# A fused state-space, attention and ternary-FFN layer: one block for three phases, and the work around the phase borders in a new order

## The chip, the cores and the metric

The kernel runs on the eight cores of one Trainium2 chip, two of the sixteen channels on each core. A core has TensorE (PE, matmuls and transposes), VectorE (DVE), ScalarE (ACT), GpSimd (POOL) and SyncE (SP), which here only issues transfers. Every engine works through its own list of instructions in order, and the engines wait for each other through semaphores. The metric is the device time of one execution, which is that of the slowest core, in microseconds (us).

## The reference, cut to what matters

```python
h = tok(x, log_dt, log_w_real, w_imag)        # state-space kernel, (16 channels, 512, 256) -> tokens x 512
# attention
Xn = (h - mean) * rsqrt(var + 1e-5) * ln_w + ln_b
Q, K, V = split(Xn @ W_in)                    # 16 heads of 32; Q and K rotated
ctx = softmax(Q K^T / sqrt(32)) @ V
a = ctx @ W_out + h
h = layernorm(h + a)
# feed-forward with ternary weights
def linear_bit(x, w, g):
    xn = g * (x * rsqrt(mean(x * x) + 1e-8))
    scale = 127 / clip(max|xn|, 1e-4)
    xq = clip(round(xn * scale), -128, 127) / scale
    s = mean|w|
    wq = round(tanh(w / (s + 1e-8))) * arctanh(s)
    return xq @ wq.T
f = linear_bit(silu(linear_bit(h, w1, g1)) * linear_bit(h, w2, g2), w3, g3)
h = layernorm(h + f)
```

A channel is 256 tokens of width 512, which a core holds as two tiles of 128 tokens. The hidden width of the feed-forward network (FFN) is 2048.

## The kernel before, in words

`program` calls three functions one after the other, and each opens a block of its own (`with nc.Block() as block`), in which every engine gets one function with its instructions in the order in which they are written. At the end of a block all five engines meet in a barrier: the first instruction of an engine in the next block is an UNCONDITIONAL_BRANCH that waits for it. There is no scheduler; the order is written out by hand.

**`s4d_phase`** makes the state-space output in eight steps (`for k in range(STEPS)`). In each step VectorE and GpSimd build small factors, ScalarE copies their first parts, and TensorE multiplies them with 64 small matmuls (L639) whose last raises `s_mm`. SyncE meanwhile streams the first FFN weight W1 through two chunk buffers (L146), of which ScalarE takes the sum of absolute values, and then loads it again in four quarters into `slot` (L138, `weights.load(sp, 0, i)`), as soon as the low halves of the attention weights that lie there are done (`attn.lo`). From the sum comes `w_inv` (`weights.invert`, L183), the factor of the tanh. Behind the last step TensorE makes the query of the first tile (`EARLY_Q`, twelve matmuls, L351 to L354), and VectorE takes the last tokens out of PSUM (L885) and normalises them into `xh` (L1766).

**`attention_phase`** has an opening (iteration c = -1, for channel 0's projections), and the iterations c = 0, 1 and 2. In the opening TensorE makes E1 (the key of tile 0: the products are E0 to E3), transposes the second tile of x (F1, L387), and makes E2 and E3. All of these and later transposes pass two PSUM banks in turn, the ring: `uses` lists the order, which gives each use a bank, and `ring_full` and `ring_free` are its semaphores. ScalarE copies the transposed x into `xT_hi` (L393), VectorE takes the rest into `xT_lo` (L398), scales the products into `qk` (L415) and rotates them (L1050 to L1054). ScalarE splits them into halves of 16 bits (L1346, L1351) and copies the transposed heads out (L1363). Among this stand the weights' steps: `squash` is ScalarE's tanh of a quarter (L188), `round` VectorE's rounding of it (L195), which frees the quarter of `slot` for the next weight, `sum_abs` (L161) the sum.

Iteration c = 1 is channel 1's attention: eight times scores and their maxima (L1239, L1496), the maxima put into `QT` (L1529), scores again (L1300), exponentials (L1391), and for each of four groups of heads the product with V (`context`, L1279, L1284), the division on VectorE (`context_out`, L1507, L1509), the high half on ScalarE (`ctx_high`, L1396) and the low half on GpSimd (`context_low`, L1099). A group's PSUM bank and its half of `cf` are those of the group two before. In the same iteration channel 0 becomes the FFN's first input: `SecondNorm` normalises it (L1812 on GpSimd, L1817 on VectorE), `first_gains` multiplies it by the two gains (L1642), `largest` takes the maximum (L1697) and the mean square, `power` its inverse root (L1649, GpSimd), `scales` and `factor` the scales (L1708 to L1718), `quantise` the rounding on ScalarE (L1686); TensorE transposes the result (`front.inputs`, L1662) and ScalarE copies it out (`inputs_out`, L1691).

GpSimd also has `Arctanh`, for each of the three weights one number in every partition: `start`, three times `halve` (fifteen instructions each, L1848 to L1864) and `series` (L1869 to L1875), every instruction waiting for the one before.

**`ffn_phase`** works on four token tiles T = 0 to 3, each in four chunks of 512 hidden columns: products (L2016), silu (L2055), value (L2138), third gain on GpSimd (L1959), square (L2046), maxima (L2102), the quantisation (L2036), transposes (L1994), the last product (L2005) and the norm (L2107). In tile 0, VectorE's queue has channel 1's residual and statistics, then the first value, then channel 1's normalisation (L1817), then everything else; GpSimd's has the rest of the third arctanh, channel 1's inverse deviation (L1812), then the gains.

## Time and profile before

| | us |
|---|---|
| median of three runs (lowest, highest) | 272.08 (271.93 to 274.97) |
| the profiled execution, its own time | 273.21 |
| its span, slowest core (core 1) | 271.4 |
| spans of the eight cores | 265.3 to 271.4 |

| engine, core 1 | busy us | share of the span | instructions |
|---|---|---|---|
| TensorE | 185.4 | 68% | 2062 |
| VectorE | 216.7 | 80% | 368 |
| ScalarE | 184.2 | 68% | 260 |
| GpSimd | 183.0 | 67% | 329 |

No engine is busy all the time. Which one is waited for changes from place to place, so the shares say little on what a moved instruction is worth, and the rows of the places themselves are read below. A row of a timeline has the start in us, the duration in us (of the whole group if an "x" count stands behind it), the engine, the line, the operation with what it writes and reads, and in brackets the time that the engine sat idle before it and what ended that.

### The profile page before, as it was taken

What the parts mean: (1) busy time and instruction counts of PE and PEld (TensorE: products, weight loads), DVE (VectorE), ACT (ScalarE), POOL (GpSimd) and SP (SyncE); (2) the same over time, 40 slices, a digit from 0 to 9 for tenths busy, and PEclk for the clock granted to TensorE, in tenths of its full rate; (3) what the DMA queues carried; (4) which work ended last, traced back from release to release, by engine and by line L of the source; (5) the groups of instructions that cost most, each with busy time, mean ns of one, the idle gap of its engine ahead of it and who ended that gap; (6) DMA issues with size and microseconds to landing.
All of it is one profiled execution on the core that took longest, in us unless ns stands there. A gap on an engine that the chain in (4) does not pass through costs nothing. (4 is left out here: it accounts for less than half of the span.)

```text
span 271.4 us, 5445 instructions; the slowest of 8 cores (265.3 to 271.4 us)
## 1 busy us (share of the span) xinstructions
PE 185.4 (68%) x2062; PEld 98.5 (36%) x2062; DVE 216.7 (80%) x368; ACT 184.2 (68%) x260; POOL 183.0 (67%) x329
## 2 busy tenths in 40 slices
PE   0198139453534979869948999539578867979881
PEld 0143107332423325445413655315234324444440
DVE  4799997996892785888896957999478879798983
ACT  2797677589772287976956669277456599787730
POOL 3688997999992118676759987678853686673600
PEclk9998657799575779999995699956979999999998
DMA  6997431723697077400006576000000000000011
GB/s 117 306 343 253 179 137 47 144 92 77 118 303 275 10 219 267 156 2 0 0 2 217 144 261 222 10 0 2 1 2 0 0 1 2 0 13 30 0 52 66
DMA packets 8666, 27.62 MB, mean 102 GB/s; under 512 B 1712, under 2 KB 1712, under 8 KB 7472
## 3 DMA queue, kind: packets, MB, share of 16 engines
q1 hardware_dynamic: 8640, 27.27, 32.1%
q8 instruction: 16, 0.26, 0.4%
q14 instruction: 10, 0.08, 0.1%
HBM read 23.86 MB, written 1.05 MB: 92 GB/s over the span
## 5 line engine op out<-in xcount | busy, mean ns | idle before, releaser
L188 ACT ACTIVATE slot<-slot,w_inv 128x2048 f32<-128x2048 f32 x12 | 23.5, 1995 | 17.4 <-DVE w_inv L183 9.1
L2016 PE MATMUL ps<-w,wi_hi 128*128 128x512 f16 x128 | 29.2, 379 | 4.1 <-ACT f_gate L2055 1.3
L639 PE MATMUL ps<-w 128*32 128x32 f32 x512 | 13.9, 227 | 23.2 <-DVE w L903 8.6
L1959 POOL TENSOR_TENSOR f_u3b<-f_vb,wi_hi 128x512 f32<-128x512 f32 x15 | 19.2, 1290 | 9.7 <-ACT f_q3b L2036 5.2
L639 PEld LDWEIGHTS ps<-w 128*32 128x32 f32 x512 | 12.5, 139 | 27.2 <-DVE w L903 16.1
L351 PE MATMUL ps<-wi_hi,xT_hi 128*128 128x512 f16 x48 | 19.7, 411 | 2.3 <-DVE xT_lo L398 2.0
L352 PE MATMUL ps<-wi_lo,xT_hi 128*128 128x512 f16 x48 | 19.9, 414 | 0.0
L1391 ACT ACTIVATE PT<-ps 128x1024 f32<-128x1024 f32 x16 | 15.5, 1021 | 6.4 <-PE ps L1300 6.4
L2016 PEld LDWEIGHTS ps<-w,wi_hi 128*128 128x128 f16 x128 | 12.0, 98 | 19.7 <-ACT wi_hi L1691 2.7
L1496 DVE TENSOR_REDUCE mneg<-ps 128x4 f16<-128x1024 f32 x16 | 18.8, 1213 | 0.2 <-PE ps L1239 0.2
L1507 DVE RECIPROCAL cf<-ps 128x256 f32<-128x256 f32 x8 | 14.0, 1752 | 4.3 <-PE ps L1289 2.3
L263 PE MATMUL ps<-slot,lnb_b 128*128 128x512 f32 x24 | 13.0, 705 | 5.1 <-DMA slot<-L_attn_W_in 5.1
L797 POOL TENSOR_TENSOR w<-ga,f_re 128x768 f32<-128x768 f32 x8 | 15.5, 1932 | 0.8 <-DVE ga L531 0.7
L1107 POOL TENSOR_TENSOR w_chunk<-PT 128x512 f32<-128x512 f32 x8 | 13.5, 1712 | 3.3 <-ACT PT L1391 3.3
L1300 PE MATMUL ps<-QT,KT 112*128 112x256 f16 x64 | 11.7, 336 | 5.7 <-ACT PT L1391 4.0
L1279 PE MATMUL ps<-PT,V 128*32 128x256 f32 x128 | 12.0, 509 | 4.3 <-DVE cf L1509 4.3
L2055 ACT ACTIVATE f_gate<-ps,f_d 128x512 f32<-128x512 f32 x16 | 10.8, 678 | 4.1 <-PE ps L2016 4.1
L354 PE MATMUL ps<-wi_hi,xT_lo 128*128 128x512 f16 x48 | 13.5, 407 | 0.0
L1239 PE MATMUL ps<-KT,QT 96*128 96x256 f16 x64 | 9.0, 273 | 5.8 <-DVE mneg L1496 5.4
L195 DVE TENSOR_SCALAR w<-slot 128x2048 f16<-128x2048 f32 x8 | 12.8, 1618 | 0.1
L2138 DVE TENSOR_TENSOR f_vb<-ps,f_gate 128x512 f32<-128x512 f32 x16 | 10.9, 684 | 1.9 <-ACT f_gate L2055 0.8
L607 PE MATMUL ps<-ga,mats 128*128 128x512 f32 x8 | 6.0, 841 | 9.1 <-DVE ga L531 7.0
(310 smaller groups left out, 627.4 us busy)
## 6 DMA issues: line engine op xcount, KB each, us to landing
slot<-L_ffn_w SPq DMA_DIRECT2D x12, 1024.0 KB, 6.9
w_chunk<-L_ffn_w SPq DMA_DIRECT2D x8, 512.0 KB, 5.6
slot<-L_attn_W_in SPq DMA_DIRECT2D x4, 768.0 KB, 10.9
f_re<-w SPq DMA_DIRECT2D x4, 288.0 KB, 2.5
f_im<-w SPq DMA_DIRECT2D x4, 288.0 KB, 2.9
slot<-L_attn_W_out SPq DMA_DIRECT2D x1, 1024.0 KB, 15.9
wi_hi<-L_ffn_g SPq DMA_DIRECT2D x1, 1024.0 KB, 6.9
out<-X SPq DMA_DIRECT2D x4, 256.0 KB, 2.0
```

What stands on the lines that cost most here:

```text
L188: act.activation(self.piece(i), self.piece(i), ACT.Tanh, scale=self.inv[:, w:w + 1]).then_inc(self.squashed, 1)
L351: pe.matmul(out, ah(k), bh(k), start=(k == 0), stop=False)
L352: pe.matmul(out, ah(k), bl(k), start=False, stop=False)
L354: ins = pe.matmul(out, al(k), bh(k), start=False, stop=(k == KD - 1))
L639: ins = pe.matmul(ps[QUADRANT * e:QUADRANT * (e + 1), bank, col + lo:col + NY * NB], r1[:, b, hh].rearrange("p u v -> p (u v)"), src[:, hh ...
L797: tt(t1[:, b, :, 1:], ga[:, h, :].unsqueeze(2).to_broadcast(tshape), f_re[:, h, Y].unsqueeze(3).to_broadcast(tshape), ALU.mult).then_inc(s ...
L1107: pool.tensor_tensor(psum_ring[y % 4], PT[:, y % 4, :, 0, :], PT[:, y % 4, :, 1, :], ALU.add).then_inc(a_sum, 1)
L1391: act.activation(PT[:, y % 4].rearrange("p h k q -> p h (k q)"), ps[:, PAIRS[pr], :], ACT.Exp, scale=SCALE).then_inc(a_exp, 1)
L1496: dve.tensor_reduce(mneg[:, j % 2, 4 * (j // 2):4 * (j // 2) + 4], ps[:, PAIRS[j % 2], :].rearrange("p b (h k) -> p (b h) k", h=2), AX.X, ...
L1507: dve.reciprocal(cf[:, g % 2, :], ps[:, bank, S:2 * S]).then_inc(a_inv, 1)
L1959: pool.tensor_tensor(u3[:, cols], v[:, cols], g3[:, cols], ALU.mult).then_inc(K["f_u3"], 1)
L2016: ins = pe.matmul(ps[:, 2 * i + j % 2, :], qT[:, t, i, k, :], wT[:, k, 512 * j:512 * j + 512], start=(k == 0), stop=(k == KD - 1))
```

## The change

- There is one block instead of three, so no barrier between the phases.
- The FFN's large buffers (`v`, `u3`, `q3`, `gate`, `sq`, `q3T`, `z`) are views of the attention's `PT`, `QT`, `KT`, `V` and `cf`.
- Opening: x's second tile is transposed ahead of the key product E1, and E1 no longer waits for the ring; `low(F1)` stands ahead of E1's way out on VectorE; `round(0, 0)` ahead of the early query's; on ScalarE `squash(0, 2)` and `squash(0, 3)` come one place later each, the last behind the halves of tile 0.
- SyncE loads W1's third and fourth quarter only when all of the state-space matmuls are done, and the one-hot rows of `KT` behind the first quarter of W2.
- Channel 1: `invert(2)` one maximum earlier, `squash(2, 2)` at the start of the iteration; `first_gains` on GpSimd instead of VectorE; the series of the second arctanh ahead of channel 0's inverse deviation; of the third arctanh one halving ahead of the gains and the powers, one behind them, the third and the series behind the last `context_low`, where they had been two ahead, one behind, and the series in the FFN's block. `scales` and `factor` of the tiles stand behind the second and third `context_out` instead of behind the first. The FFN's first input is transposed ahead of the third group of the output product.
- The table of the silu is loaded by a one-column activation behind `inputs_out`, ahead of the last `ctx_high`.

The diff, without lines that only change their indentation:

```diff
@@ Projection
-    def query_or_key(self, pe, use, j):
+    def query_or_key(self, pe, use, j, reused=True):
         bank, s, m = use
-        if m:
+        if m and reused:
             pe.wait_ge(self.ring_free[s], m)
@@ s4d_phase, sync
                 for i in range(weights.QUARTERS):
+                if i == 2:
+
+                    sp.wait_ge(s_mm, STEPS)
                     for k in attn.under(weights.Q, i):
                         sp.wait_ge(attn.lo[k], 1)
@@ attention_phase, uses
-                order += [("E", 0), ("E", 1), ("F", 1), ("E", 2), ("E", 3)]
+            order += [("E", 0), ("F", 1), ("E", 1), ("E", 2), ("E", 3)]
@@ attention_phase, gpsimd
+                front.arctanh.series(pool, second)
                     if prev and cur:
                         norm.inverse_deviation(pool, c - 1)
                     if c == 1:
-                        front.arctanh.series(pool, second)
                         front.arctanh.start(pool, third)
-                        for _ in range(Arctanh.HALVINGS - 1):
                             front.arctanh.halve(pool, third)
+                for t in range(TT):
+                    front.first_gains(pool, t, t)
                         front.power(pool, 0)
                         front.power(pool, 1)
...
                     if cur:
                         context_low(3)
+            if c == 1:
+                front.arctanh.halve(pool, third)
+                front.arctanh.series(pool, third)
@@ attention_phase, tensor
-                projection.query_or_key(pe, opening.of("E", 1), 1)
                 projection.transpose(pe, opening.of("F", 1), 0, 1)
-                pe.wait_ge(ring_free[1], 2)
+        projection.query_or_key(pe, opening.of("E", 1), 1, False)
...
-                        last_outputs(last_outputs_in, c, (0, 1, 2))
+                last_outputs(last_outputs_in, c, (0, 1))
                         front.inputs(pe, 0, 3)
+                last_outputs(last_outputs_in, c, (2,))
@@ attention_phase, scalar
                 weights.squash(act, 0, 1)
-                weights.squash(act, 0, 2)
                 projection.high(act, opening.of("F", 1), 1)
-                weights.squash(act, 0, 3)
+        weights.squash(act, 0, 2)
                 high(-1, 0)
                 high_again(-1, 0)
+        weights.squash(act, 0, 3)
...
                     if c == 1:
-                        front.quantise(act, 0)
+                front.inputs_out(act, 0, 0, 3)
+
+                act.activation(front.set_in[:], front.set_in[:], ACT.Silu).then_inc(front.K["f_table"], 1)
@@ attention_phase, vector
                 front.dve_start(dve)
-                projection.out(dve, EARLY_Q, 0)
                 weights.round(dve, 0, 0)
+        projection.out(dve, EARLY_Q, 0)
                 weights.round(dve, 0, 1)
-                projection.out(dve, opening.of("E", 1), 1)
                 projection.low(dve, opening.of("F", 1), 0, 1)
+        projection.out(dve, opening.of("E", 1), 1)
                 rotate(dve, opening, 0, a_rope[0], 0)
...
                     if c == 1:
-                        for t in range(TT):
-                            front.first_gains(dve, t, t)
-
                         weights.round(dve, 2, 0)
                         for t in range(TT):
...
                         context_out(1)
+            if c == 1:
+                front.scales(dve, 0, 0)
+                front.factor(dve, 0)
@@ ffn_phase
-        v, u3, q3 = (sb(n, [P, HID])[:] for n in ("f_vb", "f_u3b", "f_q3b"))
-        front.odd_u = sb("f_odd_u", [P, 2, D])[:]
+    PT, QT, KT, V, cf = over
+    pt = PT[:].rearrange("p y h k q -> p (y h k q)")
+    v, u3 = (pt[:, i * HID:(i + 1) * HID] for i in range(2))
...
                 pool.wait_ge(K["f_const3"], 16)
-                front.arctanh.series(pool, slice(2, 3))
@@ program
+        block = ctx.enter_context(nc.Block())
```

**TensorE, opening of the attention.** Before, from the end of the early query's last row to the second product behind the border; L557 ends the block:

```order
L354 MATMUL ps<-wi_hi,xT_lo 128x512 x4
L387 MATMUL ps<-mats,xh 128x128 x4
L351 MATMUL ps<-wi_hi,xT_hi 128x512
L352 MATMUL ps<-wi_lo,xT_hi 128x512
L351 MATMUL ps<-wi_hi,xT_hi 128x512
```

These five are the end of E1, the transposes of F1 and the start of E2. Now, from the end of the early query on:

```order
L354 MATMUL ps<-wi_hi,xT_lo 128x512 x4
L1162 UNCONDITIONAL_BRANCH
L387 MATMUL ps<-mats,xh 128x128 x4
L351 MATMUL ps<-wi_hi,xT_hi 128x512
L352 MATMUL ps<-wi_lo,xT_hi 128x512
L351 MATMUL ps<-wi_hi,xT_hi 128x512
```

The transposes come right behind the early query, and what follows them is E1 and then E2 instead of E2 alone: a whole product lies between the transposes and the first matmul that reads them.

**GpSimd, channel 1, around the powers.** In the rows `f_msq` is the mean square, `f_rms` its inverse root, `CT_lo` the low half of a context group, and arctanh the halvings. Before:

```order
L1863 TENSOR_TENSOR arctanh<-arctanh 128x1
L1864 TENSOR_TENSOR arctanh<-arctanh 128x1
L1649 TENSOR_TENSOR f_rms<-f_msq,f_halfb 128x1 x2
L1099 TENSOR_TENSOR CT_lo<-cf,CT_hi 128x256
L1848 TENSOR_TENSOR arctanh<-arctanh 128x1
```

That is the end of the third weight's second halving, the powers, `context_low(0)` and the third halving. Now:

```order
L1871 TENSOR_TENSOR arctanh<-arctanh 128x1
L1872 TENSOR_TENSOR arctanh<-arctanh 128x1
L1648 TENSOR_TENSOR wi_lo<-X,wi_lo 128x512 x2
L1648 TENSOR_TENSOR qs<-X,wi_lo 128x512 x2
L1655 TENSOR_TENSOR f_rms<-f_msq,f_halfb 128x1 x2
L1101 TENSOR_TENSOR CT_lo<-cf,CT_hi 128x256
L1856 TENSOR_TENSOR arctanh<-arctanh 128x1
```

The halving that ends here is the first; the four gains stand between it and the powers, and the second halving follows `context_low(0)`.

**GpSimd, from the last `context_low` into the FFN.** Before:

```order
L1099 TENSOR_TENSOR CT_lo<-cf,CT_hi 128x256 x3
L1072 UNCONDITIONAL_BRANCH
L1944 UNCONDITIONAL_BRANCH
L1869 TENSOR_TENSOR arctanh<-arctanh 128x1
L1870 TENSOR_SCALAR arctanh<-arctanh 128x1
```

Now:

```order
L1101 TENSOR_TENSOR CT_lo<-cf,CT_hi 128x256 x3
L1856 TENSOR_TENSOR arctanh<-arctanh 128x1
L1857 TENSOR_SCALAR arctanh<-arctanh 128x1
L1858 TENSOR_SCALAR arctanh<-arctanh 128x1
L1860 TENSOR_TENSOR arctanh<-arctanh 128x1
```

Between the last low half and channel 1's inverse deviation (L1812, now L1820) stood the series; now a whole halving of fifteen instructions stands ahead of the same series there.

## Rows read from the trace of the kernel before

**Rows 1.** The chain that ended last, core 1: start, us, engine, tile, line:

```profile
208.31 0.20 POOL arctanh L1869
...
212.72 0.71 POOL rs L1812
```

**Rows 2.** Timeline of TensorE, core 1, the border of the first two phases:

```profile
86.31 0.27 PE L639 MATMUL ps<-w 128*32 128x32 f32 x2 [3.62 <-issue]
...
87.94 0.61 PE L351 MATMUL ps<-wi_hi,xT_hi 128*128 128x512 f16 x1
...
93.11 0.38 PE L351 MATMUL ps<-wi_hi,xT_hi 128*128 128x512 f16 x1 [0.32 <-PEq L557]
...
98.29 0.39 PE L351 MATMUL ps<-wi_hi,xT_hi 128*128 128x512 f16 x1 [1.99 <-DVE xT_lo L398]
```

**Rows 3.** Stages of core 1: length, busy us of five engines, granted clock, DMA share, GB/s:

```profile
82.00:84.00 2.00, 0.58 (x21) 0.40 (x20) 0.72 (x5) 1.14 (x1) 0.86 (x1) 0.50 0.76 307
```

**Rows 4.** Page, queues of transfers, packets, MB, % of sixteen engines:

```profile
q8 instruction: 16, 0.26, 0.4%
```

**Rows 5.** Timeline of VectorE, core 1, opening:

```profile
82.66 0.17 DVE L183 RECIPROCAL w_inv<-w_inv 128x1 f32<-128x1 f32 x1
...
99.53 0.69 DVE L1054 TENSOR_TENSOR qk<-ro 128x512 f32<-128x512 f32 x1
```

**Rows 6.** Timeline of ScalarE, core 1, opening:

```profile
93.14 3.90 ACT L188 ACTIVATE slot<-slot,w_inv 128x2048 f32<-128x2048 f32 x2 [8.28 <-PEq L557]
...
100.26 0.62 ACT L1346 CAST qs<-qk 128x512 f16<-128x512 f32 x1 [0.85 <-DVE qk L1054]
...
102.35 1.90 ACT L161 ACTIVATE w<-slot 128x2048 f16<-128x2048 f32 x1
...
105.81 2.05 ACT L1363 COPY QT<-ps 96x1024 f16<-96x1024 f16 x2 [1.47 <-PE ps L1175]
108.37 0.62 ACT L1346 CAST qs<-qk 128x512 f16<-128x512 f32 x1 [0.51 <-DVE qk L1054]
```

**Rows 7.** Timeline of core 4, end of the first phase:

```profile
89.33 0.27 PE L639 MATMUL ps<-w 128*32 128x32 f32 x2 [4.07 <-issue]
```

**Rows 8.** Timeline of ScalarE, core 4, opening:

```profile
108.39 0.62 ACT L1346 CAST qs<-qk 128x512 f16<-128x512 f32 x1 [0.51 <-DVE qk L1054]
```

**Rows 9.** Spans of the cores: us, mean granted clock:

```profile
core 4: 270.8 us, clock 0.859
```

**Rows 10.** Timeline of VectorE, core 1, channel 1:

```profile
179.65 1.22 DVE L1529 COPY QT<-mrow 16x4096 f16<-16x4096 f16 x1
...
181.96 1.29 DVE L1642 TENSOR_TENSOR wi_lo<-X,wi_lo 128x512 f32<-128x512 f32 x2
...
194.05 0.33 DVE L1708 TENSOR_SCALAR f_top<-f_amaxb,f_rms 128x1 f32<-128x1 f32 x2 [3.44 <-POOL f_rms L1649]
...
201.86 1.76 DVE L1507 RECIPROCAL cf<-ps 128x256 f32<-128x256 f32 x1 [1.62 <-PE ps L1284]
```

**Rows 11.** Timeline of GpSimd, core 1, channel 1 and first FFN tile:

```profile
175.00 0.70 POOL L1812 TENSOR_TENSOR rs<-ve,minus_half 128x2 f32<-128x2 f32 x1 [1.00 <-DVE ve L1807]
...
179.80 1.12 POOL L1875 TENSOR_SCALAR at<-arctanh 128x1 f32<-128x1 f32 x1
...
195.05 0.19 POOL L1848 TENSOR_TENSOR arctanh<-arctanh 128x1 f32<-128x1 f32 x1
...
199.91 0.67 POOL L1099 TENSOR_TENSOR CT_lo<-cf,CT_hi 128x256 f16<-128x256 f32 x1
...
204.59 1.14 POOL L1099 TENSOR_TENSOR CT_lo<-cf,CT_hi 128x256 f16<-128x256 f32 x1 [3.09 <-ACT CT_hi L1396]
...
221.00 2.53 POOL L1642 TENSOR_TENSOR wi_lo<-X,wi_lo 128x512 f32<-128x512 f32 x2
```

**Rows 12.** Timeline of ScalarE, core 1, end of channel 1:

```profile
206.20 1.12 ACT L1691 ACTIVATE wi_hi<-ps,f_off 128x1024 f16<-128x1024 f16 x1 [1.69 <-PE ps L1662]
...
208.29 1.28 ACT L2055 ACT_TABLE_LOAD   x1 [0.27 <-PEq L1072]
```

2314 lines of the change are left out of this document (1156 added, 1158 removed).

## Prediction

> **What bounds the kernel now.** I began with the chain that ended last, read backwards: its shares are spread over all engines, so no engine is the bound and each border has to be read for itself. Of its middle part the reader should see one thing: GpSimd works through the series of the third arctanh, then channel 1's inverse deviation, and VectorE's normalisation follows [rows 1]. That deviation ends at 212.72 + 0.71 = 213.43 us. The span is 271.4, so 58.0 us of feed-forward work follow it, and a microsecond at this point is a microsecond of the end.
>
> The second view is TensorE's timeline at the border of the first two phases. TensorE stands still for 3.62 us inside the last state-space step, with no releaser but "issue" [rows 2]. In that stretch the granted clock is 0.50 and the transfer engines are 76% busy at 307 GB/s [rows 3]. The page lists a queue of instructions, 16 packets with 0.26 MB, so 16 KB each [rows 4]. I read the stall as TensorE waiting for its next instructions, whose packets stand behind the quarters of W1. It begins when `w_inv` is made [rows 5], since TensorE's part of that is its last row before the gap. The barrier is small for TensorE (0.32 us) and large for ScalarE, 8.28 us of idle time [rows 2, 6]; but ScalarE catches up ahead of the halves of tile 1 at 108.37, which wait for VectorE's rotation [rows 6]. I take that point, called H1, as the opening's end: everything of channel 0 follows from it. On core 4 the same stall is 4.07 us and H1 is at 108.39 [rows 7, 8], and its span is 270.8 [rows 9]; cores 1 and 4 are the two I follow.
>
> **The change: opening.** SyncE's new wait keeps W1's third and fourth quarter out of the queues until the state-space matmuls end. If my reading holds, the stall goes: the early query starts at 87.94 − 3.62 = 84.3 on core 1. What follows, from rows of core 1: the early query took 93.11 − 87.94 − 0.32 = 4.85 us at a low clock, its matmuls 0.61 us long against 0.38 behind the border; E1, twelve such matmuls, and the transposes took 98.29 − 1.99 − 93.11 = 3.2, so that at the high clock I put the query at 2.6; the way out of PSUM is 0.75, and the rotation ends at 99.53 + 0.69 = 100.2, with 2.1 us of work in it (an estimate from four operations of 0.4 to 0.7 us like the 0.69 one) [rows 2, 5]. That is 8.6 to 10.9 us; I take 10.4, near the low clock, as the engine was slow when the stretch began. In the old order F1's way to `xT_lo` stood between, and cost 1.99 us of TensorE's time [rows 2]; now E1 covers it. Rotation of tile 0 so ends at 84.3 + 10.4 = 94.7.
>
> Then ScalarE sets the pace, because `squash(0, 3)` now stands behind the halves of tile 0. The halves take 102.35 − 100.26 = 2.1, the squash 3.90 / 2 = 1.95 to 2.0, the sum 1.9, and the head copies 2.05 [rows 6]: 8.1 us in all. H1 comes at 102.8 instead of 108.37: a gain of 5.5. On core 4, by the same sum, the stall of 4.07 ends at 89.33 and 1.6 us of matmuls follow, so the query would start at 86.9 without it, and H1 is at 86.9 + 10.4 + 8.1 = 105.4: a gain of 3.0. By the two clocks it is 2.5 to 4.8 there. The delayed quarters, some 2.1 MB at the 307 GB/s of rows 3, need 6.8 us from 84.3 or 86.9, so they lie in `slot` at 91.1 or 93.7; the squashes that want them come at about 92 and 97, so this is hidden with a microsecond to spare. If that cover is short, ScalarE still has the 8.1 us of which VectorE's path leaves none; each microsecond of lateness would then cost one.
>
> The Trainium skill ("Runtime: NRT & Kernel Launch", Instruction fetch mechanics) says that each engine's instructions are refilled in 16 KiB blocks of 256 by a queue that the sequencer drives itself, ahead of use, and takes the fetch as hidden by the pace of issue. The packets of rows 4 have that size. By hidden fetches the idle time of rows 2 would have another cause and the wait would not remove it; that is the second rival below.
>
> **The change: channel 1.** This is where it costs. `first_gains` leaves VectorE, where four of them took 1.29 / 2 = 0.65 us each [rows 10], and goes to GpSimd, where two of the same kind take 2.53, or 1.27 each [rows 11]: 5.1 us instead of 2.6. VectorE needs their result for the maxima that stand ahead of its first `context_out`, so it waits for GpSimd there. GpSimd's list, at the old clock times of core 1:
> - The series of the second arctanh, one place ahead of the deviation, fills its 1.00 us of idle time [rows 11]: 178.4, deviation 179.2, start of the third 179.5.
> - One halving. The undisturbed one ran from 195.05 to 199.91, 4.86 us [rows 11]. It lies under the copy into `QT` at 179.65, under which the row beside it on GpSimd took 1.12 instead of 0.19 [rows 10, 11], and under a rounding. I add 2.1 us for both: 186.5.
> - Gains to 191.6, maxima on VectorE, powers to about 195. Before, VectorE waited 3.44 us for the same powers and went on at 194.05 [rows 10]. The second `context_out` so ends about as before.
> - `context_low(0)`, the second halving (4.86) to about 201.3, `context_low(1)` at 202.0. The product behind it feeds the last `context_out`, at 202.1 instead of 201.86 [rows 10].
> - The table load of 1.28 us moves ahead of the last `ctx_high` [rows 12]; with `inputs_out` in front of it that one ends at 206.9, and the last `context_low`, at 204.59 + 1.14 before [rows 11], at 207.6.
> - Now a halving of 4.86 stands ahead of the series, whose length is 212.72 − 208.31 = 4.41 [rows 1]: 207.6 + 4.9 + 4.4 + 0.7 = 217.6, against 213.43. The third halving used to lie beside other work, between 195.05 and 199.91; its new place has no cover.
>
> The loss is 4.2 us. Its lower bound with GpSimd still last: `context_low(3)` not later and not held, 204.59 + 0.67 = 205.3, and 205.3 + 4.9 + 4.4 + 0.7 = 215.3, a loss of 1.8. I take 4.2, since the waits in between add up in order. The barrier that goes (ScalarE's table load began 0.27 us after the branch [rows 12]) frees the residual earlier, which nobody waits for: the deviation waits for GpSimd. What the earlier silu table saves is covered too, as VectorE's first value stands ahead of the normalisation that is late.
>
> The Trainium skill ("ScalarE: Activation LUTs", What ACT_TABLE_LOAD costs) puts a switch at about 1283 ns plus a drain of about 1380 ns. The trace has 1.28 us, and the silu begins 0.01 us behind it [rows 12]; the drain does not show there. If it came in the new place, the last `ctx_high` and the end would be 1.4 us later, and the time below 274.0.
>
> The buffers laid over the attention's cost nothing in the sum: their first writers follow the last readers on the same data anyway. The FFN's first input ahead of the third group of outputs lets ScalarE's `inputs_out` start earlier by one group of matmuls; it is in the 206.9.
>
> **Sum.** Core 1: 271.4 − 5.5 + 4.2 = 270.1. Core 4: 270.8 − 3.0 + 4.2 = 272.0, the slowest now: 0.6 more than 271.4. The spans of the other six were 265.3 to 270.6 and lose at most the same 4.2; the nearest, core 3, has a gap to lose as core 1 has. The profiled execution took 273.21 for its span of 271.4 and stands 1.1 above the median of the runs, 272.08. Against the median the forecast is 272.7 us: no difference that can be measured, a gain and a loss that cancel.
>
> **Rivals.**
> First, faster: GpSimd isn't last at the third arctanh. For it: its instructions are of 0.19 us with gaps, and what holds them up comes and goes with VectorE's work, which moves. Against: the list above has hardly any idle time. With the lower bound of 1.8 core 4 ends at 269.6, a time of 270.3. If VectorE's statistics decide instead, they can come about 0.5 us earlier than before, as the barrier is gone: core 4 at 267.3, a time of 268.0. With the high clock in the opening as well, 266.2.
>
> Second, slower: the stall stays. The place is the last state-space step, the mechanism that TensorE's gap comes from something other than the two late quarters, the first two for one, or from a fetch that is simply slow. For it: the first two quarters are still loaded there. Against: the gaps of cores 1 and 4 fall on the busiest stretch of the transfers. Price on core 4: H1 = 91.0 + 10.4 + 8.1 = 109.5, 1.1 later than before, since the squash stands in the way; 270.8 + 1.1 + 4.2 = 276.1, a time of 276.8. It decides once less than 1.1 of the 4.07 us go, as H1 is then no earlier than before.
>
> Third, the change does less than it says: the gap shrinks by half. Core 4 then ends at 274.0, a time of 274.7.
>
> **How the numbers follow.** The forecast has 0.52 (270.8 to 274.0 with its terms' bounds), the first rival 0.25, the second 0.10, the third 0.08, and 0.05 is for what I haven't seen. The range goes from the first rival's middle case to the second rival, 267.9 to 276.8 us, leaving out its fastest case and the unseen. A measurement here tells 2% from no change, so 5.4 us: faster than 266.6 has 0.10 (a third of the first rival, and some of the unseen), slower than 277.5 has 0.07 (half of the second rival, the rest unseen), and 0.83 is left.
>
> **What would show it.** TensorE's last state-space step without an idle of microseconds on cores 1 and 4, and the early query at about 84.3 and 86.9. H1 at about 103 and 105. In channel 1 VectorE waiting 5 to 6 us for the gains (L1648), and on GpSimd fifteen halving rows behind the last `context_low` that end in a deviation (L1820) which the chain names. From there to the end still 58 us. I am wrong if the chain passes that place on VectorE or ScalarE, if the gap in the last step is still there, or if the last `ctx_high` isn't behind the table load.

## The result and the profile after

The changed kernel takes 277.52 us in the median of four runs (276.73 to 278.64), against 272.0 us before. The ratio is 1.0153, with a 95% interval from 1.0105 to 1.0201: slower by about 4 us, 276.2 us if the ratio is put on the old median. The forecast was 272.7 and the range 267.9 to 276.8. Slower by over 2% lies at the edge of the interval. The median by itself, 277.52, is above the upper end of the range; by the ratio the time is 0.6 us below it. This and all ratios below leave out executions in which the cores of one die took some per cent longer at a lower clock.

| profiled execution | before, core 1 | after, core 5 | difference |
|---|---|---|---|
| start of the early query | 87.9 | 85.8 | −2.1 |
| from there to H1 | 20.4 | 18.3 | −2.1 |
| H1 to channel 0's copy into `QT` | 23.7 | 27.2 | +3.4 |
| to channel 1's copy into `QT` | 47.5 | 46.7 | −0.8 |
| to the end of channel 1's inverse deviation | 33.8 | 38.9 | +5.1 |
| to the end of the span | 58.0 | 57.9 | −0.1 |
| span | 271.4 | 274.8 | +3.4 |

These five marks cut the span in six, and I use them for every kernel below. They come from the timelines: the first L351 of TensorE, the first high half of tile 1 on ScalarE (H1), the starts of the two copies into `QT`, and the end of the deviation on GpSimd. The columns are of two different cores; core 5 before had 85.3, 17.6, 23.7, 46.7, 33.9 and 58.0 us.

First the border of the first two phases. TensorE's timeline of core 5 after the change; a bracket has the idle time and what ended it:

```profile
84.22 0.27 PE L641 MATMUL ps<-w 128*32 128x32 f32 x2 [0.89 <-issue]
...
85.85 0.61 PE L351 MATMUL ps<-wi_hi,xT_hi 128*128 128x512 f16 x1
```

The gap of [rows 2] and [rows 7] has shrunk: 0.89 us here, 0.58 to 1.06 on five others, none on cores 4 and 7. Another one some 3 us ahead of it, in the same step, stays on four cores: 0.33 us on core 5, 0.90 on core 0, 1.54 on core 3 and 1.69 on core 6, where it was 1.99 before. The query starts at 83.4 to 86.3 us on the eight cores; before, it was 85.2 to 91.0.

The trace's records of single transfers say more on these gaps. Every gap over 0.5 us in this stretch with no releaser ends 1.27 to 1.56 us behind the end of a 16 KB packet of the instruction queue of [rows 4]: 13 gaps on the eight cores before, 9 after. On core 1 before, the gap begins at 82.69, the packet runs from 83.90 to 84.82, and TensorE goes on at 86.31. On core 5 after, the packet runs from 81.83 to 82.72, the gap begins at 83.33, and TensorE goes on at 84.22. By these records TensorE was waiting for instructions, and what changed is when their packet came.

What follows H1 is new. TensorE's timeline of core 5, then stages of it (length, busy us of TensorE, of its weight loads, VectorE, ScalarE and GpSimd, then granted clock, transfer share and GB/s):

```profile
106.46 1.90 PE L1181 MATMUL ps<-f_ident,qs 128*96 128x128 f16 x16 [2.12 <-ACT ks L1357]
116.29 0.61 PE L1244 MATMUL ps<-KT,QT 96*128 96x256 f16 x4 [1.82 <-DVE mneg L1504]
```

```profile
104.00:106.00 2.00, 0.34 (x2) 0.00 (x0) 1.21 (x2) 2.00 (x5) 1.58 (x5) 1.00 1.12 258
106.00:108.00 2.00, 1.54 (x15) 1.53 (x16) 1.92 (x7) 2.00 (x3) 1.39 (x6) 0.64 0.84 356
108.00:110.00 2.00, 2.00 (x21) 1.93 (x20) 0.62 (x4) 2.00 (x4) 1.40 (x5) 0.51 0.21 86
110.00:112.00 2.00, 2.00 (x12) 0.94 (x11) 1.76 (x5) 0.85 (x1) 1.59 (x6) 1.00 0.00 0
114.00:116.00 2.00, 0.47 (x5) 0.17 (x2) 2.00 (x3) 2.00 (x3) 1.55 (x6) 1.00 0.03 8
116.00:118.00 2.00, 1.19 (x7) 0.75 (x8) 2.00 (x3) 2.00 (x5) 1.46 (x7) 0.70 0.00 0
118.00:120.00 2.00, 2.00 (x8) 0.81 (x6) 1.71 (x2) 1.94 (x3) 1.42 (x8) 0.50 0.00 0
120.00:122.00 2.00, 2.00 (x6) 0.71 (x5) 0.00 (x0) 0.00 (x0) 1.40 (x8) 0.50 0.00 0
```

TensorE stands idle for 2.12 us, waiting for ScalarE's halves of tile 1, and behind that its granted clock is 0.64 and 0.51 of full speed, so near the lower of its two levels (1.2 GHz); then it waits 1.82 us for a row maximum, and the clock falls to 0.50 again. The second wait is in the old kernel too; the first is new at this place. All eight cores have both waits (the first is 3.25 us on core 0, 2.11 or 2.12 on the others), but not both falls. On core 7 the clock stays at 1.00, and its stretch from H1 to the copy is 23.7 us, as it was on seven of eight cores before. Cores 2, 3 and 4 have the fall behind the second wait alone: 25.2, 24.9 and 24.8 us. Cores 0, 1, 5 and 6 have both: 26.5, 27.2, 27.2 and 25.6.

The old kernel has such a fall too, ahead of H1. Behind the wait of 1.99 us [rows 2] the matmuls of core 1 take 0.63 instead of 0.38 us:

```profile
98.73 0.38 PE L351 MATMUL ps<-wi_hi,xT_hi 128*128 128x512 f16 x1
...
99.29 0.63 PE L351 MATMUL ps<-wi_hi,xT_hi 128*128 128x512 f16 x1
```

Channel 1, on core 5. VectorE's timeline:

```profile
188.12 1.22 DVE L1704 TENSOR_REDUCE f_amaxb<-wi_lo 128x2 f32<-128x1024 f32 x1 [6.70 <-POOL wi_lo L1648]
...
216.91 1.93 DVE L1825 TENSOR_SCALAR X<-qkv_bias,mv,rs 128x512 f32<-128x512 f32 x2 [5.10 <-POOL rs L1820]
```

GpSimd's:

```profile
178.25 1.04 POOL L1856 TENSOR_TENSOR arctanh<-arctanh 128x1 f32<-128x1 f32 x1
...
185.54 2.55 POOL L1648 TENSOR_TENSOR wi_lo<-X,wi_lo 128x512 f32<-128x512 f32 x2
188.03 2.51 POOL L1648 TENSOR_TENSOR qs<-X,wi_lo 128x512 f32<-128x512 f32 x2
...
206.26 0.69 POOL L1101 TENSOR_TENSOR CT_lo<-cf,CT_hi 128x256 f16<-128x256 f32 x1 [4.84 <-ACT CT_hi L1402]
206.91 0.19 POOL L1856 TENSOR_TENSOR arctanh<-arctanh 128x1 f32<-128x1 f32 x1
...
216.18 0.70 POOL L1820 TENSOR_TENSOR rs<-ve,minus_half 128x2 f32<-128x2 f32 x1
```

The gains take 1.25 us each, and VectorE waits 6.70 us for them. The last `context_low` waits 4.84 us, and behind it GpSimd has 9.3 us of halving and series before the deviation. VectorE's normalisation waits 5.10 us for that, and 4.2 to 5.3 us on the other cores.

ScalarE, around the moved table load:

```profile
203.26 1.11 ACT L1698 ACTIVATE wi_hi<-ps,f_off 128x1024 f16<-128x1024 f16 x1 [2.59 <-PE ps L1669]
204.39 1.28 ACT L1445 ACT_TABLE_LOAD   x1
205.69 0.20 ACT L1445 ACTIVATE f_set_in<-f_set_in 128x1 f32<-128x1 f32 x1
205.79 0.39 ACT L1402 CAST CT_hi<-cf 128x256 f16<-128x256 f32 x1
```

### The profile page after: what moved, and what is told of

The parts are those of the page before. It is cut to its first block, busy times and chain, and to the rows that moved or that the text cites. A ratio compares the mean times of both kernels' runs of the same rounds, so it can differ in the third digit from the quotient of the medians.

```text
span 274.8 us, 5424 instructions; the slowest of 8 cores (268.2 to 274.8 us)
## 1 busy us (share of the span) xinstructions
PE 187.5 (68%) x2062; PEld 100.5 (37%) x2062; DVE 213.5 (78%) x365; ACT 184.4 (67%) x261; POOL 187.3 (68%) x333
## 4 chain that ended last, share of the span: by engine, by line
POOL 37%; PE 20%; DVE 16%; issue 14%; ACT 7%; DMA 3%; SPq 1%; POOLq 0%; DVEq 0%; ACTq 0%
POOL w_chunk L1109 3%; DMA attn_ln<-L_attn_ln_b 3%; PE ps L351 3%; PE ps L2013 3%; PE ps L352 2%; PE ps L354 2%; PE ps L641 2%; POOL PT L1967 2%; POOL wi_lo L1648 2%; PE ps L2024 2%; POOL w L799 2%; POOL first_of_third L801 1%; PE ps L1181 1%; PE ps L1284 1%; POOL CT_lo L1101 1%
## 5 line engine op out<-in xcount | busy, mean ns | idle before, releaser
L2024 PE MATMUL ps<-w,wi_hi 128*128 128x512 f16 x128 | 30.6, 392 | 5.3 <-DVE PT L2146 4.5
L1967 POOL TENSOR_TENSOR PT<-PT,wi_hi 128x512 f32<-128x512 f32 x15 | 19.2, 1288 | 9.8 <-ACT QT L2044 5.1
L2024 PEld LDWEIGHTS ps<-w,wi_hi 128*128 128x128 f16 x128 | 12.3, 100 | 21.8 <-DVE PT L2146 5.9
L351 PE MATMUL ps<-wi_hi,xT_hi 128*128 128x512 f16 x48 | 20.2, 422 | 0.0
L263 PE MATMUL ps<-slot,lnb_b 128*128 128x512 f32 x24 | 12.4, 681 | 6.0 <-DMA slot<-L_attn_W_in 6.0
L2063 ACT ACTIVATE KT<-ps,f_d 128x512 f32<-128x512 f32 x16 | 10.8, 680 | 6.8 <-PE ps L2024 6.8
L1244 PE MATMUL ps<-KT,QT 96*128 96x256 f16 x64 | 9.8, 291 | 6.5 <-DVE mneg L1504 6.0
L2146 DVE TENSOR_TENSOR PT<-ps,KT 128x512 f32<-128x512 f32 x16 | 10.9, 684 | 2.3 <-PE ps L2024 1.4
```

Of the source, the lines that this page charges most:

```text
L351: pe.matmul(out, ah(k), bh(k), start=(k == 0), stop=False)
L1967: pool.tensor_tensor(u3[:, cols], v[:, cols], g3[:, cols], ALU.mult).then_inc(K["f_u3"], 1)
L2024: ins = pe.matmul(ps[:, 2 * i + j % 2, :], qT[:, t, i, k, :], wT[:, k, 512 * j:512 * j + 512], start=(k == 0), stop=(k == KD - 1))
```

## The experiments

Ratios are to the kernel before on the same chip, with 95% intervals. The first four kernels ran together, then four, then four, each on another chip, and on the third chip the higher level of the granted clock was 0.81 for all kernels where it was 1.00 on the others, so absolute times of that group stand only beside each other. Lines of profiles are those of the slowest core unless another is named.

### The tail of GpSimd's list: halve_early

```diff
+            if c == 1:
+                front.arctanh.halve(pool, third)
             if cur:
                 context_low(3)
             if c == 1:
-                front.arctanh.halve(pool, third)
                 front.arctanh.series(pool, third)
```

> The changed kernel with one edit: the last halving of the third arctanh stands ahead of the last context_low on GpSimd, in the 4.8 us that GpSimd idles there, and only the series stays behind it. Nothing is left out. Theory A (the tail of GpSimd's list is what channel 1 loses): from the copy into QT of channel 1 to the end of the inverse deviation it takes about 34 us instead of the 38 to 39 of the changed kernel, and the whole is 4 to 5 us faster than the changed kernel, about 272 us. Rival B (the loss is from what stands before the last context_low: gains on GpSimd, table load): the deviation comes at most 1 us earlier, about 276 us. Rival C (VectorE's statistics are next to be late): 2 to 3 us of the 4.5.

Ratio 1.0123 [1.0078, 1.0168], not to be told from the changed kernel's 1.0153. GpSimd on core 7, and VectorE beside it:

```profile
203.53 1.06 POOL L1863 TENSOR_TENSOR arctanh<-arctanh 128x1 f32<-128x1 f32 x1
204.68 1.25 POOL L1864 TENSOR_SCALAR arctanh<-arctanh 128x1 f32<-128x1 f32 x1
...
208.67 0.67 POOL L1101 TENSOR_TENSOR CT_lo<-cf,CT_hi 128x256 f16<-128x256 f32 x1
...
214.41 0.70 POOL L1821 TENSOR_TENSOR rs<-ve,minus_half 128x2 f32<-128x2 f32 x1 [0.79 <-DVE ve L1816]
```

```profile
203.33 2.55 DVE L195 TENSOR_SCALAR slot<-slot 128x2048 f16<-128x2048 f32 x2
...
210.89 0.75 DVE L1803 SCALAR_TENSOR_TENSOR qkv_bias<-ps,uno,X 128x512 f32<-128x512 f32 x1 [4.62 <-PE ps L1228]
```

In the 4.8 us the halving didn't fit: two of its instructions took 1.06 and 1.25 us instead of 0.19 while VectorE rounded. The last `context_low` came at 30.3 to 31.0 us behind the copy into `QT`, some 2.4 later than after the change (27.8 to 28.9), and with it the outputs and the statistics. The deviation was done 36.1 to 36.7 us behind the copy instead of 37.7 to 38.9, but the rest took 59.9 to 60.5 us instead of 58: VectorE's first value, which used to be done before the deviation, now comes behind it, as TensorE's products wait for the outputs. Theory A failed as stated. The rival's time held, but not its "at most 1 us earlier" for the deviation. The statistics were next to be late, as C has it (0.79 us), but nothing of C's 2 to 3 us arrived at the end.

### The gains: gains_dve

```diff
-                for t in range(TT):
-                    front.first_gains(pool, t, t)
                 front.power(pool, 0)
...
             if c == 1:
+                for t in range(TT):
+                    front.first_gains(dve, t, t)
                 weights.round(dve, 2, 0)
```

> The changed kernel with first_gains back on VectorE, ahead of the rounding. Theory A: the powers come some 3 us earlier, but the last context_low hardly moves, as it waits for ScalarE behind the transposed inputs and the table load; the deviation comes 0 to 1 us earlier and the time is 275.5 to 277. Rival B (the gains on GpSimd are the loss): 3 to 4 us faster, about 273.

Ratio 0.9964 [0.9931, 0.9997]. All groups of the context move up: the last `context_out` ends 19.6 to 20.4 us behind the copy into `QT` instead of 24.4 to 25.6, and the deviation is done at 33.0 to 33.8 instead of 37.7 to 38.9. GpSimd, core 6:

```profile
201.95 0.67 POOL L1101 TENSOR_TENSOR CT_lo<-cf,CT_hi 128x256 f16<-128x256 f32 x1 [4.38 <-ACT CT_hi L1400]
...
211.84 0.70 POOL L1820 TENSOR_TENSOR rs<-ve,minus_half 128x2 f32<-128x2 f32 x1
```

The rival was right: 4 to 5 us of the way to the deviation hang on where the gains stand. With them back, the deviation comes as in the kernel before, which had a barrier at the place of the halving. Whether the gains would do as well on GpSimd ahead of the first halving, instead of behind it, was not run.

### All of channel 1 as before: old_channel1

Back are GpSimd's, ScalarE's, VectorE's and TensorE's order of channel 1; block and opening stay:

```diff
             if prev and cur:
                 norm.inverse_deviation(pool, c - 1)
             if c == 1:
+                front.arctanh.series(pool, second)
                 front.arctanh.start(pool, third)
+                front.arctanh.halve(pool, third)
                 front.arctanh.halve(pool, third)
-                for t in range(TT):
-                    front.first_gains(pool, t, t)
...
-                front.arctanh.halve(pool, third)
                 front.arctanh.series(pool, third)
```

> The changed kernel with all of channel 1's order from the kernel before (gains, arctanh, squash, scales, order of the transposed inputs, no early silu table), but one block and the new opening. Theory A: from the copy into QT to the deviation 33.8 us as before, except that the series needs no barrier; the time about 4.5 us under the changed kernel, 271.5 to 272.5, so that the opening and the block together are worth about nothing. Rival (the opening is a real gain hidden by channel 1): 268 to 270.

Ratio 0.9864 [0.9785, 0.9943]: faster. From the copy to the deviation 30.9 to 32.5 us, where the kernel before had 33.7 to 33.9. GpSimd's list is the same; what went is the barrier between the last `context_low` and the series. On core 1 of the kernel before it was this idle time of GpSimd, which stood ready with the series (L1072 is the branch at the end of the block):

```profile
204.59 1.14 POOL L1099 TENSOR_TENSOR CT_lo<-cf,CT_hi 128x256 f16<-128x256 f32 x1 [3.09 <-ACT CT_hi L1396]
208.31 0.19 POOL L1869 TENSOR_TENSOR arctanh<-arctanh 128x1 f32<-128x1 f32 x1 [2.57 <-POOLq L1072]
```

By the ratios the kernel is some 8 us under the changed one, more than theory A's 4.5. It is the rival's time, but not for the rival's reason: H1 to the copy was 25.7 to 27.3 us here, so the new opening's loss is in it.

### The old order in the opening: old_opening

```diff
+        pe.wait_ge(first_norm.out, 2)
+        projection.query_or_key(pe, opening.of("E", 1), 1)
         projection.transpose(pe, opening.of("F", 1), 0, 1)
-        projection.query_or_key(pe, opening.of("E", 1), 1, False)
+        pe.wait_ge(ring_free[1], 2)
...
         weights.squash(act, 0, 1)
-        projection.high(act, opening.of("F", 1), 1)
         weights.squash(act, 0, 2)
+        projection.high(act, opening.of("F", 1), 1)
+        weights.squash(act, 0, 3)
         high(-1, 0)
         high_again(-1, 0)
-        weights.squash(act, 0, 3)
```

> The changed kernel with the opening's order from before (E1 ahead of the transposes of F1, both squashes early on ScalarE, VectorE's old order); SyncE's wait for the state-space matmuls stays, and channel 1 is the changed one. TensorE waits for the normalised tokens ahead of E1, in place of the barrier. Theory D (in the new order TensorE runs ahead and then stands idle for two microseconds at H1, and its clock falls behind that on five or six cores, up to 3.4 us from H1 to the copy into QT): the stretch from H1 to the copy is 23.7 to 25 us on all cores, and the time is 1 to 3 us under the changed kernel, 273.5 to 275.5. Rival E (the clock falls by the core and the run, whatever the order): the stretch has 25 to 27 us on some cores still, and the time is that of the changed kernel or up to 2 us over it, since the rotation of tile 0 comes later.

Ratio 1.0101 [0.9988, 1.0214], inconclusive in time. H1 to the copy is 23.7 us on four cores and 25.2 to 25.4 on the other four, which is between the two theories: D had at most 25, E 25 to 27 on some. The clock falls only behind the second wait there. From the query to H1 it is 16.8 to 20.5 us instead of 17.6 to 18.7: the old order has its own late cores.

### TensorE's idle time at H1: fill

```diff
+        projection.product(pe, V_BANK, 0, 2)
         values(-1, 0)
```

> The changed kernel with one addition: TensorE makes the value product of tile 0 twice (twelve more matmuls of 512 columns, 2.6 us, into the same bank, no result changed) just ahead of its 2.1 us of idle time at H1. Theory D (TensorE's clock falls behind that idle time, and this costs up to 3.4 us from H1 to the copy into QT): the idle time before the head transposes of tile 1 is under 0.5 us, the granted clock there stays at 1.0, and the stretch from H1 to the copy is 23.7 to 24.5 us on at least six of eight cores; the time is 1.5 to 3 us under the changed kernel. Rival E (the clock falls whatever TensorE does there): the stretch keeps 24.8 to 27.2 us, the time that of the changed kernel or 0.5 us over it.

Ratio 1.0076 [1.0024, 1.0129], some 2 us under the changed kernel by the ratios, which come from two chips and whose intervals meet. On core 6 TensorE goes from the second product to the transposes without a wait:

```profile
108.07 1.03 PE L354 MATMUL ps<-wi_hi,xT_lo 128*128 128x512 f16 x4
108.93 1.15 PE L1181 MATMUL ps<-f_ident,qs 128*96 128x128 f16 x16
```

H1 to the copy is 23.7, 23.7, 23.7, 25.2, 23.7, 25.4, 25.2 and 24.9 us: nothing over 25.4. Work that is thrown away made this stretch shorter. The four cores at 25 have the fall behind the second wait, which was not filled; on none does the clock fall behind the first. Theory D had six of eight cores under 24.5 us; there were four.

### Taking the wait away: sum_later

```diff
         weights.squash(act, 0, 3)
-        weights.sum_abs(act, 1, 0)
...
         for i in range(2, 7):
             stack_out(-1, opening, i)
+        weights.sum_abs(act, 1, 0)
```

> The changed kernel with ScalarE's first sum of W2 (1.9 us) moved from ahead of the head copies and the halves of tile 1 to behind the last head copy of the opening. Theory D: H1 comes up to 2 us earlier, when VectorE's rotation is done, TensorE's idle time there goes to about 0.5 us or less and its clock stays up: from the early query to the copy into QT 41.5 to 42 us on most cores instead of 42 to 45.5, and the time is 2 to 4 us under the changed kernel. Rival E: only H1 moves, 1 to 2 us, and the sum's 1.9 us come back later on ScalarE: no difference to 1 us.

Ratio 0.9957 [0.9914, 1.0], so some 5 us under the changed kernel by the ratios, which come from two chips. H1 is 15.7 to 16.4 us behind the query, 1.9 less, and TensorE's wait there has shrunk from 2.12 us to this (core 6):

```profile
103.96 0.62 PE L1181 MATMUL ps<-f_ident,qs 128*96 128x128 f16 x8 [0.24 <-ACT ks L1357]
```

H1 to the copy: 23.8 on three cores, 25.2 to 25.4 on five, with the fall behind the second wait only. The sum costs nothing that shows in its new place: from copy to copy it is 46.6 to 47.5 us, as in the changed kernel.

### The block by itself: block_only

The changed kernel with the edits of old_channel1 and old_opening together, and without SyncE's wait.

> One block for three phases and the buffers laid over the attention's, with the opening's order, channel 1's order and SyncE's transfers as in the kernel before (TensorE waits for the normalised tokens ahead of E1 in place of the barrier). Theory: the stall of the last state-space step is there again (2 to 4 us), as nothing holds W1's quarters back; from channel 1's copy into QT to the end of the deviation 31 to 32.5 us as in the run with the old channel 1, against 33.9 before; so 2 to 3 us under the kernel before, ratio 0.99. Rival (the block by itself costs, by the colder instruction stream or the shared buffers): as the kernel before or slower.

Ratio 0.9865 [0.9736, 0.9994]. The stall is back on cores 1, 2, 4 and 6 (2.98 to 3.53 us; 1.98 to 2.15 on the others), and yet its ratio is that of old_channel1. The deviation is done 31.4 to 32.5 us behind the copy; on core 4:

```profile
204.42 1.14 POOL L1098 TENSOR_TENSOR CT_lo<-cf,CT_hi 128x256 f16<-128x256 f32 x1 [3.26 <-ACT CT_hi L1398]
...
211.19 0.70 POOL L1814 TENSOR_TENSOR rs<-ve,minus_half 128x2 f32<-128x2 f32 x1 [0.30 <-DVE ve L1809]
```

On core 1, where GpSimd is last, the series follows the low half at once, against 2.57 us of idle time before:

```profile
201.75 1.14 POOL L1098 TENSOR_TENSOR CT_lo<-cf,CT_hi 128x256 f16<-128x256 f32 x1 [2.30 <-ACT CT_hi L1398]
202.86 1.17 POOL L1871 TENSOR_TENSOR arctanh<-arctanh 128x1 f32<-128x1 f32 x1
```

VectorE's statistics are last on core 4 and four others, by 0.30 to 0.33 us: little more was to be had from GpSimd. The block pays by itself, although H1 to the copy is 25.4 us on seven cores and 26.7 on one here. That the buffers laid over the attention's add or cost nothing was not tried apart from it.

### Without SyncE's wait: no_wait

```diff
-                if i == 2:
-                    sp.wait_ge(s_mm, STEPS)
```

> The changed kernel without SyncE's wait for the state-space matmuls ahead of W1's third quarter. Theory F (the stall of 3.6 to 4.1 us in the last step is the instruction fetch behind those quarters): a gap of 2 to 4 us named issue is back ahead of the last L641 group on at least four cores, and the early query begins up to 4 us later there. Rival G (the stall went for another reason, the one block or the new order): no gap over 1.5 us and the query at 83.4 to 86.3 us as in the changed kernel.

Ratio 1.0201 [1.0065, 1.0336], from two runs. The gap is back on five cores, 2.42 to 3.47 us; core 4, TensorE and the stage in which it stands still:

```profile
88.79 0.27 PE L638 MATMUL ps<-w 128*32 128x32 f32 x2 [3.25 <-issue]
```

```profile
86.00:88.00 2.00, 0.00 (x0) 0.00 (x0) 0.00 (x0) 2.00 (x2) 0.00 (x0) 0.50 1.02 307
```

TensorE has nothing in those 2 us while the transfer engines are full. All 13 gaps over 0.5 us without a releaser end 1.30 to 1.53 us behind a packet of the instruction queue (on core 4 it ends at 87.44). Theory F holds.

### The wait alone, on the kernel before: before_wait

```diff
                 for i in range(weights.QUARTERS):
+                    if i == 2:
+                        sp.wait_ge(s_mm, STEPS)
```

> The kernel before with one addition: SyncE waits for all state-space matmuls ahead of W1's third quarter. Theory F: no gap over 1.5 us in the last state-space step, the early query at 83.5 to 87 us on all cores, from the copy into QT to the end as before (33.9 and 58.0); the slowest core 1 to 3 us under the kernel before. Rival: the squash of the late quarters is late now (8.3 us of idle ScalarE become more) and H1 comes at the old time.

Ratio 0.9917 [0.9882, 0.9951], 2.3 us: one line of the change, by itself. The gap ahead of the last group is 0.73 to 1.33 us or none, but one ahead of it, ending at 80.6 to 81.3 us, has 1.59, 2.60 and 2.09 us on cores 0, 1 and 3. There the first two quarters are still loaded (a transfer share of 0.98 and 0.99 on core 1 from 76 to 80 us). The 1.5 us that I expected at most held only for the place that the wait protects. The query starts at 84.2 to 86.4 us, and the marks of channel 1 are the old ones (33.8 to 33.9, then 58). From the query to H1 it is 18.8 to 21.8 us; on this chip there is no trace of the kernel before to set beside it.

### Together: mix, mix_b and mix_e0

mix is the edits of gains_dve, halve_early and sum_later on the changed kernel. mix_b has GpSimd's list of old_channel1 and sum_later. mix_e0 adds to mix:

```diff
-                if nxt and j in (3, 5, 7):
-                    projection.query_or_key(pe, r.of("E", j // 2 - 1), j // 2 - 1)
+                if nxt and j in ((1, 5, 7) if c == 0 else (3, 5, 7)):
+                    n = max(j // 2 - 1, 0)
+                    projection.query_or_key(pe, r.of("E", n), n)
```

> The changed kernel with three edits together: first_gains on VectorE, the last halving of the third arctanh ahead of the last context_low, the first sum of W2 behind the last head copy of the opening. Theory A: with the gains off GpSimd the halving fits its idle time better: from channel 1's copy into QT to the end of the deviation 30 to 31.5 us (33.5 with the gains alone, 38 in the changed kernel), 58 from there; H1 as in the run with the later sum. So 7 to 9 us under the changed kernel, ratio to the kernel before 0.975 to 0.985. Rival (the halving collides with VectorE's rounding and pushes the last context_low and everything behind it as it did alone): 33 us or more, and over 58 behind it; ratio 0.985 to 0.995.

> The changed kernel with GpSimd's old list of channel 1 (gains on VectorE, two halvings of the third arctanh ahead of the powers, one behind context_low(0)), the series right behind the last context_low without a barrier, and the later sum in the opening; the other edits of the change stay (early silu table, transposed inputs ahead of the third group, later scales). Theory A: 29.5 to 31.5 us from the copy into QT to the end of the deviation, as nothing is left behind the last context_low but the series; ratio 0.975 to 0.985. Rival (the powers come late again and hold context_low(0) and the third context_out): 31.5 to 33 us.

> The kernel mix with one more edit: in iteration 0 TensorE makes the first query product of channel 1 behind the second scores instead of behind the fourth, in the 1.8 us in which it idles for the row maxima. Theory D (TensorE's clock falls behind idle time of about 2 us on many cores, and this costs 1.6 us there): the stretch from H1 to the copy into QT is 23.0 to 24.5 us on all cores instead of 25.2 to 25.4 on five of eight, and the time is 1 to 2 us under mix. Rival E (the drop comes whatever TensorE does there): 25 us or more on several cores, no difference from mix.

| | ratio | query to H1 | H1 to copy | copy to deviation | rest |
|---|---|---|---|---|---|
| mix | 0.9792 [0.9748, 0.9836] | 17.1 to 17.8 | 26.6 to 27.8 | 31.6 to 31.8 | 58.7 to 59.1 |
| mix_b | 0.9854 [0.9807, 0.9902] | 16.8 to 17.5 | 26.6 to 28.8 | 32.2 to 35.6 | 58.1 to 59.2 |
| mix_e0 | 0.9758 [0.9704, 0.9811] | 16.9 to 17.7 | 25.7 | 31.3 to 32.1 | 59.0 to 60.0 |

mix_e0 has the best ratio, 2.4% under the kernel before; its interval overlaps that of mix. mix came within theory A's ratio, but a little late at the deviation (A had 30 to 31.5) and with a longer rest, which is the rival's part. With gains_dve, halve_early and the changed kernel, mix gives all four combinations of the two edits of channel 1. The deviation ends behind the copy at 37.7 to 38.9 us with neither, 36.1 to 36.7 with the halving moved, 33.0 to 33.8 with the gains moved, and 31.6 to 31.8 with both.

In mix_b the rival's way was right: the powers are done 15.2 to 17.0 us behind the copy (9.0 to 9.1 in mix) and the third `context_out` 18.1 to 19.9 (16.8 to 17.0). It took longer than its 31.5 to 33 us on seven of eight cores. The clock, on core 2 of mix and then of mix_e0 (0.81 is the higher level on this chip):

```profile
116.00:118.00 2.00, 0.70 (x4) 0.33 (x4) 2.00 (x2) 2.00 (x3) 1.50 (x7) 0.80 0.00 0
118.00:120.00 2.00, 1.78 (x7) 0.99 (x8) 2.00 (x3) 2.00 (x3) 1.50 (x7) 0.50 0.00 0
120.00:122.00 2.00, 2.00 (x7) 0.72 (x6) 0.52 (x1) 0.78 (x2) 1.38 (x8) 0.60 0.00 0
```

```profile
116.00:118.00 2.00, 2.00 (x9) 0.80 (x8) 1.94 (x2) 2.00 (x3) 1.50 (x7) 0.81 0.00 0
118.00:120.00 2.00, 1.52 (x10) 0.87 (x8) 0.97 (x1) 2.00 (x3) 1.50 (x7) 0.81 0.00 0
120.00:122.00 2.00, 1.38 (x11) 1.08 (x12) 2.00 (x4) 0.57 (x2) 1.41 (x8) 0.81 0.00 0
```

In mix TensorE is busy for 0.70 of the 2 us, and 0.50 and 0.60 follow. In mix the fall is there on six cores. In mix_e0 the moved product fills the place, the clock stays at 0.81 on all eight, and the stretch is 25.7 us on each, 0.9 to 2.1 less. That is more than the 23.0 to 24.5 us of the expectation, which was put at a clock of 1.00. The product is also work that is then missing elsewhere, so not all of that need be the clock.

## Why the prediction came out as it did

**The gap in the last state-space step: right.** It shrank when the two quarters came later, came back without the wait, and the wait alone is worth 2.3 us on the old kernel. The gaps end 1.3 to 1.6 us behind a packet of instructions, so the reading as late instructions stands too. The early query was forecast at 84.3 us on core 1 and came at 83.8; on core 4 at 86.9, and it was 83.7, where `w_inv` was made 3.6 us sooner, for which the sum had no term; why it was is open. The Trainium skill's hidden fetch ("Runtime: NRT & Kernel Launch", Instruction fetch mechanics) did not hold in this stretch: 2.42 to 3.47 us of TensorE's time passed without work on five cores of no_wait.

**H1: right on core 1, 4.2 us too late on core 4.** 102.8 was forecast on core 1 and it was 102.0; 105.4 on core 4, and it was 101.2, mostly by the earlier query. ScalarE did set the pace: on core 5 from the halves of tile 0 to H1 it was 7.7 us (104.14 − 96.46), against 8.1 in the sum. The late quarter held a squash up by 0.60 us on core 5, ahead of 2.40 us in which ScalarE waited for the rotation anyway, so that it was hidden as forecast.

**"The spans of the other six ... lose at most the same 4.2": wrong.** Core 5, the fastest before at 265.3, is the slowest at 274.8, and core 0 went from 265.7 to 273.9. Neither had much of a stall to lose (1.78 us on core 5), and both have the new order's price: on core 5 the query came 0.6 us later and the way to H1, with the squash ahead of the sum, was 0.6 us longer (102.93 before, 104.14 now), channel 1 5.0 us longer. I had priced that on core 4 for the second rival only, and not for the cores without a stall.

**Left out of the sum: TensorE's clock.** The same ScalarE bound that I worked out to 8.1 us leaves TensorE without work for 2.1 us, and I priced ScalarE's lateness but not what an idle TensorE costs afterwards. From H1 to the copy up to 3.4 us were lost, more than the 1.2 and less than the 5.0 of the other two terms on core 5. fill, sum_later and mix_e0 show the tie: where the wait was filled or removed, the fall behind it was gone, and with it the longest stretches. Why the clock stays up on some cores and falls on others behind the same wait is open: the 1.82 us wait cost one core of eight before and, with the same TensorE work around it, all eight in block_only.

**Channel 1: the size was right, the cause only half.** 4.2 us were forecast; on the same core the deviation is 3.8 to 5.0 us later behind the copy, and VectorE waits for it as described. But I put the loss on the third halving that lost its cover. The runs say otherwise: the halving moved ahead of the last `context_low` brought the deviation some 2 us forward and changed nothing in the time, and the gains moved back gave 4 to 5 us in both. The step that failed is "the third halving used to lie beside other work; its new place has no cover", as the account of the 4.2. The times of that list were near: the second `context_out` ends 17.6 to 18.2 us behind the copy, 18.5 before. What I didn't see is what the same list gives without the moved gains. With the gains on VectorE all groups come forward, which I put down to the later scales (no run moved them alone): the last `context_out` ends 20.4 us behind the copy at the latest. In the changed kernel the gains on GpSimd hold it at 24.4 to 25.6, where it had been before (23.5 to 24.4) or later. In gains_dve that gain pays for the halving in the tail.

**The barrier: wrong.** "Frees the residual earlier, which nobody waits for" overlooks that GpSimd stood at the barrier too, from the last `context_low` to the series, and it was on the chain. Without it the old channel 1 ends 1.4 to 2.5 us sooner on the same core in block_only (31.4 to 32.5 against 33.7 to 33.9), and old_channel1 shows the same. The sum had this gain without naming it, as it put the halving right behind the last `context_low`, where 2.57 us of idle time had been. Against the old list in the same block, the new one costs 5.5 to 7.5 us on the same core, and not 4.2.

**The table load: right.** 1.28 us, and the next activation begins 0.02 us behind it (204.39 + 1.28, then 205.69), in the new place too. The drain in the Trainium skill ("ScalarE: Activation LUTs", What ACT_TABLE_LOAD costs) is not to be seen here either.

**The rivals.** The second rival's time, 276.8, is near the measured one, but its mechanism did not happen. That the time lies in the range owes something to luck: the range reaches that far for this rival's sake. The first failed: GpSimd was last on all eight cores. So did the third: less than half of the gap was left on either core followed. The sum came out 3.5 us low, by the clock and the cores that I didn't follow.

## What to carry to other kernels

In a sum over several cores, price an edit on the core that has nothing to gain from it, since it may be the slowest afterwards. When an engine upstream becomes the bound, look at what TensorE does meanwhile: an idle stretch of 2 us was paid for again in the matmuls behind it, and a filled one was not. An operation that moves to another in-order engine costs not only its longer time there, but also the wait behind what stands ahead of it: the gains were 2.5 us longer on GpSimd and stood behind a halving, VectorE waited 6.70 us for them, and all that followed came 4 to 5 us later. A barrier costs the engine that stands at it with ready work: 2.57 us of GpSimd here, where TensorE's own wait was 0.32. And where TensorE stands still with no releaser, look for the packets of its instructions among the transfers.

## What was not expected of the hardware

The clock fell behind an idle stretch of 1.8 to 2.1 us of TensorE on some cores and not on others, in one and the same execution (core 7 at 1.00, core 5 at 0.50). Twelve more matmuls whose result is not used made a stretch shorter: it had up to 27.2 us without them and at most 25.4 with them. Small GpSimd instructions of 0.19 us took 1.06 to 1.25 us beside VectorE's rounding of 2048 columns, so that the halving of 4.86 us took 6.8 and no longer fitted into the 4.8 us. TensorE stood still for up to 4.07 us for want of instructions while bulk transfers filled the queues, and went on 1.3 to 1.6 us behind the end of a 16 KB packet.
